# Attention on edge-count matrices: a sixth of seven weight products moved from VectorE to GpSimd, and its clip to ScalarE

## The diff under test

`ON_POOL` lists the source tiles of each chunk whose weights GpSimd makes. The change adds `j = 2`. Everything else follows from the list: GpSimd weighs 0, 1, 2, 3, 4 and 6, VectorE only 5; ScalarE gives `j = 2` the ReLU and exponential passes in place of the single one; the semaphore counts that TensorE, VectorE and the loading queue wait for follow the list's length.

```
-ON_POOL = (0, 1, 3, 4, 6)
+ON_POOL = (0, 1, 2, 3, 4, 6)
```

## The program it belongs to

```
messages = in_states @ W_msg.T
s_from = messages @ attn_w[:D]
s_to = messages @ attn_w[D:]
e = s_from[src] + s_to[dst]
e = jnp.where(e >= 0, e, LEAKY_SLOPE * e)
seg_max = jax.ops.segment_max(e, dst, num_segments=n_nodes)
e_exp = jnp.exp(e - seg_max[dst])
seg_sum = jax.ops.segment_sum(e_exp, dst, num_segments=n_nodes)
alpha = e_exp / seg_sum[dst]
merged = jax.ops.segment_sum(alpha[:, None] * messages[src], dst, num_segments=n_nodes)
out = in_states @ W_res.T * sigmoid(coef) + relu(merged)
```

## The kernel as it stood

| | |
|---|---|
| time, median of 3 runs | 5401.07 us (5396.73 to 5407.59) |
| profiled execution | 5402.11 us, span 5400.4 us |
| attention's products | 4085.8 to 5065.5 us of the span |
| share of the span busy: PE, DVE, ACT, POOL | 79%, 72%, 40%, 46% |
| sweep for the maxima on DVE, line 2207 | 42 times, mean 7907 ns |
| exponent on DVE, line 2236 | 343 times, mean 1141 ns |
| product on POOL, line 2067 | 245 times, 1877/1897/8455 ns (least, median, most) |
| product on DVE, line 2250 | 98 times, 1081/1650/2639 ns |
| ACT passes: ReLU, line 2155; exponential after it, line 2157; single exponential, line 2159 | 1032, 951, 1026 ns |

### Its profile

How to read it: one execution, slowest core, us unless ns; L and a number is a source line. 1 busy time by engine, 2 the same in 40 slices (tenths; PEclk the granted TensorE clock), 3 DMA queues, 4 the chain that set the end, 5 groups by cost and what they waited for, 6 DMA issues and landing times. The chain is left out here.

```text
span 5400.4 us, 157686 instructions
## 1 busy us (share of the span) xinstructions
PE 4255.0 (79%) x54120; PEld 3217.5 (60%) x54121; DVE 3896.1 (72%) x8546; ACT 2159.3 (40%) x3589; POOL 2461.6 (46%) x2046
## 2 busy tenths in 40 slices
PE   5677877788777777774999999998955666666698
PEld 2355655566555555553666666664535666666687
DVE  5177777777877878787777777772068999999822
ACT  2223333333333333333666666660035555555500
POOL 0277777777777777771000000000006776676400
PEclk8898888888888888887999999999977888888899
DMA  5555555655655555563766666668924433343398
GB/s 219 171 168 174 175 175 178 181 175 177 180 179 174 175 173 178 172 180 130 243 229 225 225 226 223 220 205 288 298 93 149 154 143 143 148 153 128 118 298 274
DMA packets 643371, 1014.38 MB, mean 188 GB/s; under 512 B 146947, under 2 KB 525550, under 8 KB 624718
## 3 DMA queue, kind: packets, MB, share of 16 engines
q1 hardware_dynamic: 483910, 703.54, 39.6%
q10 hardware_dynamic: 102920, 194.09, 9.6%
q0 software_dynamic: 56448, 115.72, 8.7%
HBM read 731.91 MB, written 281.17 MB: 188 GB/s over the span
## 5 line engine op out<-in xcount | busy, mean ns | idle before, releaser
L645 POOL DMA_INDIRECT f_rows<-table,f_recs x1715 | 1684.9, 982 | 696.5 <-issue 650.8
L758 PE MATMUL f_acc<-f_rows,f_hot 128*128 128x264 f32 x3430 | 1051.5, 464 | 321.4 <-DVEq L961 151.2
L758 PEld LDWEIGHTS f_acc<-f_rows,f_hot 128*128 128x128 f32 x3430 | 755.4, 229 | 481.7 <-issue 168.0
L2117 PE MATMUL a_psum<-state_and_spare,a_weights 128*128 (+1 forms) x4802 | 654.7, 306 | 315.8 <-DVE a_weights L2250 190.1
L2067 POOL TENSOR_TENSOR a_weights<-a_powers,a_counts 128x896 f32<-128x896 f16 x245 | 711.5, 2908 | 320.3 <-ACT a_powers L2157 287.7
L2117 PEld LDWEIGHTS a_psum<-state_and_spare,a_weights 128*128 128x128 f32 x4802 | 643.7, 221 | 329.7 <-issue 224.5
L1266 ACT ACTIVATE g_grow<-g_gps 128x512 f16<-128x512 f32 x1225 | 667.3, 595 | 348.3 <-PE g_gps L1203 348.3
L1223 PE MATMUL g_zps<-g_ohot,g_grow 32*128 32x256 f16 x19992 | 656.9, 270 | 0.1
L1305 DVE TENSOR_SCALAR g_ohot<-count,slot_target 128x256 f16<-128x256 f16 x2499 | 530.5, 280 | 84.0 <-PE g_zps L1223 83.9
L1187 POOL DMA_INDIRECT g_grow<-high_low_rows,g_lcur x49 | 46.2, 943 | 1120.6 <-PE g_zps L1223 1001.2
L1223 PEld LDWEIGHTS g_zps<-g_ohot,g_grow 32*128 32x128 f16 x19992 | 458.6, 93 | 158.9 <-issue 109.1
(11 more groups left out here) (279 smaller groups left out, 5430.7 us busy)
## 6 DMA issues: line engine op xcount, KB each, us to landing
f_rows<-in_edge_attr SPq DMA_DIRECT2D x343, 320.0 KB, 3.2
g_srow<-slot_sources SPq DMA_DIRECT2D x245, 320.0 KB, 6.2
counts_by_destination_f<-f_counts_by_destination ACTq DMA_DIRECT2D x343, 224.0 KB, 3.5
g_counts_then_penalty<-counts_by_destination_f SPq DMA_DIRECT2D x49, 1568.0 KB
no_edge_penalty<-g_counts_then_penalty SPq DMA_DIRECT2D x49, 1568.0 KB
s_ring<-counts_by_destination_f SPq DMA_DIRECT2D x98, 784.0 KB
a_pen<-no_edge_penalty SPq DMA_DIRECT2D x49, 1568.0 KB, 9.9
a_counts<-counts_by_source_f SPq DMA_DIRECT2D x49, 1568.0 KB, 6.7
```

The costliest lines, as they stand in the source:

```text
L645: e.indirect_dma_start(out=rows[:, j, 0:D], out_offset=None, in_=k.table_d[0], in_offset=bass.IndirectOffsetOnAxis(ap=recs[:, j, 4:5].bitc ...
L758: m = e.matmul(acc[:, 0:GW], hot[:, j, :], rows[:, j, :], start=j == 0, stop=j == SLOTS - 1)
L2117: m = e.matmul(psum[:, 4 + i // 3, i % 3 * (D + 4):i % 3 * (D + 4) + D + 1], weights[:, j, i * P:(i + 1) * P], k.msg[:, bass.ds(hb * SEG + ...
```

## On the chip

The kernel needs nearly the same time, 0.21% less.

The changed kernel takes 5392.73 us (median of 14 runs, 5387.43 to 5398.44) against 5403.62 us for the kernel before on the same chips (14 runs, 5394.83 to 5414.47): ratio 0.9979, 95% interval 0.9971 to 0.9987. It is faster by about 11 us, a fifth of a per cent. The profiled execution took 5387.43 us, its span 5385.7 us.

What follows compares the result with a forecast made beforehand. It took chunks with sweeps as bound by VectorE and its turn-taking with GpSimd. Minus 15 us there, plus 7 at group ends, plus 7 in the last group gave minus 1 to 2: 5399 us, range 5373 to 5432.

Steps and rivals of the forecast that it cites:

- The turn-taking that it relied on: In chunks with sweeps, a GpSimd product that stands against VectorE's sweep waits for its end; the sweep reads 8.4 or 6.7 us.
- 1.65 us leave VectorE, and GpSimd's chain takes their place: Chunks with sweeps: VectorE loses a product of about 1.65 us, but the seventh exponent must wait for GpSimd's third product.
- 0.3 to 0.4 us less a chunk, minus 15 us in all: Chunks with sweeps: about 18.9 us instead of a mean of about 19.2, 42 times.
- the sweep gets in ahead of the product that GpSimd has queued: Chunks with sweeps: waiting VectorE gets in between two queued GpSimd products, so the sweep goes ahead of j = 4.
- The named way to a slowdown: j = 4 slips ahead of every sweep: chunk 20.8 us, time about 5470 us; half the chunks, 5435; slower given 0.30.
- a group's end costs 1.2 us more each: Group ends: last summing has three tiles instead of two at 2.5 us each, partly overlapped; six times, plus 7 us.
- ScalarE's extra pass adds 7 us in the last group: Last group, without sweeps: ScalarE runs without gaps at 11.65 us a chunk; the extra ReLU pass adds 1.0 us, seven times.

## Review

### Why the prediction was right on the order of the work and undersized the gain

The prediction was 5399 us, "no change", from three terms: chunks with sweeps 15 us less, group ends 7 more, the last group 7 more. The time was 5392.7 us, inside its range, and a gain of 0.21% is a real one. The turn-taking that it relied on was right; two terms were mis-sized.

**Main cause.** VectorE's sweep over 6272 columns and GpSimd's products never run at the same time: whichever comes second waits for the other's end. In the kernel before, GpSimd's fifth product of a chunk (source tile 4) started 0.04 us ahead of the sweep in 30 of the 42 chunks and went first, and the sweep then read 8.4 us. In the other 12 the two were asked for as close together, but the sweep went first and read 6.7 us, and the product 8.45. The interval from one sweep's end to the next was usually 19.67 or 17.95 us (mean 19.33). With the change the seventh exponent waits for GpSimd's third product, the fourth comes just before the sweep and the fifth always behind it: all sweeps read 7.1 to 7.4 us, all intervals 18.75 us. That is 0.58 us less in each of the 36 intervals inside the six groups, 20.8 us. It is the order that gains, not the product taken from VectorE. With every product left where it was, and GpSimd's fifth only held until the seventh exponent was made, the kernel took 5357.9 us against 5390.5 us, ratio 0.9935, more than the change brings; its usual interval was 17.95 us. With the changed kernel's products and the sweep held until GpSimd's fifth was done, it took 5487.1 us against 5400.3, 21.12 us an interval.

The Trainium skill, "SBUF — State Buffer", section "SBUF: two separate sides", states such an exclusive lock of a port pair, between a VectorE instruction with two inputs in SBUF and a GpSimd instruction that reads SBUF, held for the whole instruction by whichever starts first. The traces here agree on the lock, by the 8.4 and 6.7 us of the sweep and the 8.23 us of a product that alone takes 1.9. They agree on who gets it where the sweep's start is 0.45 us or more ahead of the product's. Where the two starts lie within 0.05 us they don't decide it as recorded: the product's was ahead by 0.031 to 0.038 us in the 12 chunks that the sweep won, by 0.038 to 0.048 us in the 30 that it lost. VectorE's exponent, which reads one operand from PSUM, agrees too: all 343 read 1.13 to 1.15 us.

**The step "1.65 us leave VectorE, and GpSimd's chain takes their place".** Right. With the product of source tile 2 left out altogether (one run) an interval was still 17.78 us: on VectorE it costs 0.17 us in the same order of the sweep. On GpSimd it costs 18.75 - 17.78 = 0.97 us, of which 0.2 is ScalarE's extra pass. So the change pays 0.8 us a chunk and gets back 1.38 (19.33 - 17.95) by the order.

**The step "0.3 to 0.4 us less a chunk, minus 15 us in all".** Mis-sized. The mean interval before was 19.33, not 19.2 us, as it had been taken from the sweep's mean duration alone. The fifth interval of a group has some 0.3 us more in all groups but the first (19.96 in place of 19.67), and once 1.84 us more, since there VectorE comes back from the sweep 0.4 us later. Also, 3 of the 12 short sweeps stand in first chunks, which no such interval counts. After, it was 18.75, not 18.9 us. The term was -22 us (20.8 in the intervals, 0.9 in the first chunk), not -15.

**The step "the sweep gets in ahead of the product that GpSimd has queued".** Right in all 42 chunks. The named way to a slowdown, the product slipping in ahead, didn't happen; forced by a wait ahead of the sweep, it cost 2.37 us an interval, not 1.9.

**The step "a group's end costs 1.2 us more each".** Mis-sized. Across a group's end, from sweep to sweep, it was 34.26 us against 33.76 on average, so 0.5 us more; in the five such intervals that is 2.5 us, where the prediction had 7 in six. The end that it was read from was the shortest of the six: 8.0 us from the last sweep's read-out to the closing, 9.2 with the change, so 1.2 us more there. TensorE summed three tiles in 7.2 us where two had taken 5.0, but began 0.9 us earlier (2.0 us after the read-out and not 2.9). The other ends had taken 8.4 to 9.9 us and now took 9.2 as well. The average over the first five was 8.4, so 0.8 us more, and 0.3 us came back in the next group's first chunk, which again has a sweep.

**The step "ScalarE's extra pass adds 7 us in the last group".** Right. A chunk there grew from 11.65 to 12.68 us, with ScalarE's passes back to back in both kernels, and from the sixth closing to the last it was 94.2 us before and 101.2 after. The 6.3 us from the last sweep's end to the last closing (104.1 to 110.4) are less only because the sixth group's end took 9.2 us in place of 9.9. Yet taking the pass away again, with the product left on GpSimd (one run), gives back only 0.56 of the 1.03 us: a chunk was 12.12 us, which GpSimd's six products and a wait of 0.33 us ahead of them then filled. The pass also costs 0.2 us in a chunk with a sweep, which the prediction had left out.

The terms as measured, -22, +2.5 and +6.3, give -13 us between the two traces, whose spans differ by 14.7; the medians differ by 10.9 us. Both mis-sized terms made the gain too small, so they didn't cancel; the time lies inside the range because the range was much wider than either error. Why VectorE's start after the fifth sweep is late stays open. It comes 0.9 us after the read-out in the three kernels where VectorE makes two products a chunk, in all groups with sweeps but the first, and 0.5 us in those where it makes one.

### What to carry to other kernels

Where two engines exclude each other, look at which of them stands ahead of the long instruction, not only at how much work each has: here the two came within 0.05 us of each other in every chunk, and which went first decided over 1.7 us. Two lengths of one instruction in a trace (6.7 and 8.4 us) told of such a race here, and fixing its order by a wait on something that the engine has just done costs little, while a wait on the long instruction's own end came 0.53 us late and gave back a good part (19 us gained where the other wait gained 33). An engine's high busy share (VectorE's 72% here) doesn't say that taking work from it helps: most of the 1.65 us a chunk that were freed became waiting for the other engine.

### What the runs showed of the hardware

- A waiting engine can go before the next product queued on the other. VectorE's product, asked for at 4709.56 us, took 1.16 us although GpSimd's product before it ran to 4709.77 and the next one, whose recorded start is 4709.73, was queued; that one read 2.7 us. In the changed kernel VectorE's sweep, asked for while GpSimd's fourth product ran, began as that ended in 42 of 42 chunks (7.1 to 7.4 us); the fifth product's start is recorded 0.05 us later. Where VectorE asked only after the next product had begun, its own took 2.63 us.
- Released by a semaphore from VectorE, GpSimd began 0.53 us after the sweep's read-out. A product already waiting for the sweep ended 1.8 us after the read-out, no more than the 1.9 us that it takes alone.
